# A decoder kernel: the turned maxima in another bank, the slot loop's rings, and four row scatters in the last attention turn

### What is the reference?

```python
x = _layernorm(x + _L0_attn_ref(x, ...))
x = _layernorm(x + _L0_xattn_ref(x, ctx, ctx, ...))
x = _layernorm(x + _L0_ffn_ref(x, ...))
x = _layernorm(x + _L1_attn_ref(x, ...))           # 16 heads of 16
x = _layernorm(x + _L1_xattn_ref(x, ctx, ...))     # causal softmax, 16 heads
x = _layernorm(x + _L1_ffn_ref(x, ...))            # experts

# _L1_xattn_ref
scores = jnp.einsum('bqhd,bkhd->bhqk', q, k) * SCALE
scores = jnp.where(causal[None, None, :, :], scores, -jnp.inf)
probs = jax.nn.softmax(scores, axis=-1)
y = jnp.einsum('bhqk,bkhd->bqhd', probs, v)

# _L1_ffn_ref: 16 experts, 4 for each token, and a shared part
topk_idx, tw = _route(x, router_w, bias)
h = jnp.einsum('td,edf->etf', x, gate_w)
u = jnp.einsum('td,edf->etf', x, up_w)
y = jnp.einsum('etf,efd->etd', silu(h) * u, down_w)
routed = jnp.einsum('etd,te->td', y, combine)
sh = silu(x @ sh_gate_w) * (x @ sh_up_w) @ sh_down_w
return routed + sh
```

### What does the change do?

The turned maxima go to the free half of bank 1 instead of bank 0, with the waits that this needs, and their turning and copying stand at the end of an iteration instead of the start of the next one. A slot's row numbers are copied out of the loaded tile (s_n), so the load of a later slot into that tile waits for VectorE's product (q_yc) instead of the landing of the slot's scatter. The first half's running sums and weights move one turn earlier, its positions (f_pos_) and its placement (f_place_) into the last attention turn, and its first four row scatters ahead of the last powers (ln_power) on GpSimd. The scatters mixed between slots are 14 instead of 17, the slots with two of them 5 instead of 7.

```diff
+EARLY = 4
-MIXED, PAIRED = 17, 7
+MIXED, PAIRED = 14, 5
...
+        s_n = A(YR).bitcast(I32)
...
             def load_slot(t):
                 if not t.peeled or t.b >= SR:
-                    sp.wait_ge(l_sy[t.ring(NY, SR)], 16 * (t.lap(NY, SR) + 1))
+                    wait(sp, q_yc, t, 1, back=SR)
...
+            def f_early_(t):
+                if t.b == B - 1:
+                    for i in range(EARLY):
+                        f_scatter_(i)
...
-                rounds.append([(two(ln_power(round)), 7), (two(e_final_), 7),
+                rounds.append([(two(f_early_), 7), (two(ln_power(round)), 7), (two(e_final_), 7),
...
-            for i in range(B * TOPK - MIXED):
+            for i in range(EARLY, B * TOPK - MIXED):
                 f_scatter_(i)
...
-                number = s_x[t.ring(SR)].bitcast(I32)[:, D + E + half:D + E + 1 + half]
+                number = s_n[:, t.ring(YR):t.ring(YR) + 1]
...
             def f_turn_(t):
...
+                if t.b + 2 < B:
+                    wait(pe, r_mc, turn(t.b + 2), 1)
...
             def r_turn_(t):
                 wait(pe, r_part, t, 4)
-                wait(pe, d_y.again(1), t, 1, back=2)
-                if t.b == 0:
-                    wait(pe, d_bk.again(0), turn(B - 1), 1)
-                pe.matmul(bank[0][:, 0:P], r_parts, r_ident, start=True, stop=True).then_inc(r_mp.sem, 1)
+                wait(pe, f_lc, t, 1, back=3)
+                pe.matmul(bank[1][:, D:D + P], r_parts, r_ident, start=True, stop=True).then_inc(r_mp.sem, 1)
...
                 def d_proj_(t, n=n, round=round, weight=weight):
...
+                    if n == 1 and t.b > 1:
+                        wait(pe, r_mc, turn(t.b - 2), 1)
...
                 def d_pv_(t, n=n):
...
                         wait(pe, r_exp, t, NQ)
-                        if t.b < B - 1:
-                            wait(pe, r_mc, turn(t.b + 1), 1)
-                        else:
-                            wait(pe, d_y.again(1), t, 1, back=1)
+                        wait(pe, d_y.again(1), t, 1, back=1)
...
-                rounds.append([(one(d_pT_(0)), 5), (two(r_begin_), 4), (two(r_turn_), 5), (one(d_proj_), 3),
+                rounds.append([(one(d_pT_(0)), 5), (two(r_begin_), 4), (one(d_proj_), 3),
...
-                               (two(h_fill_(1)), 6), (two(d_out_), 6), (two(f_lg_), 7), (two(h_fill_(0)), 5),
-                               (two(h_fill_(2)), 6), (two(r_next_), 3), (two(d_turn_e_), 2),
-                               (two(f_first_pos_), 7), (two(h_fill_(3)), 7)])
+                               (two(h_fill_(1)), 6), (two(f_first_pos_), 6), (two(d_out_), 6), (two(f_lg_), 7),
+                               (two(h_fill_(0)), 5),
+                               (two(h_fill_(2)), 6), (two(r_next_), 3), (two(d_turn_e_), 2), (two(r_turn_), 4),
+                               (two(h_fill_(3)), 7)])
...
-                    act.copy(r_mT[t.p], bank[0][:, 0:P]).then_inc(r_mc.sem, 1)
+                    act.copy(r_mT[t.p], bank[1][:, D:D + P]).then_inc(r_mc.sem, 1)
...
-                               (two(r_mc_), 5), (two(d_qkc_), 3), (two(h_fill_(1)), 6), (two(r_exp_(0)), 5),
+                               (two(d_qkc_), 3), (two(h_fill_(1)), 6), (two(r_exp_(0)), 5),
...
-                               (two(turned_rows), 2), (two(h_fill_(3)), 7)])
+                               (two(r_mc_), 4), (two(turned_rows), 2), (two(h_fill_(3)), 7)])
...
                     f_top_(0, 3)
                     f_take_(0, 3)
-                if t.b == HB + 7:
                     f_sums_(0)
                     f_weights_(0)
...
+            def f_first_place_(t):
+                if t.b == B - 1:
+                    dve.wait_ge(l_fc, 32)
+                    dve.wait_ge(f_pos, 1)
+                    f_place_(0)
...
-                               (two(d_y_), 6), (two(f_first_half_), 6), (two(h_first_(1)), 6)])
+                               (two(f_first_place_), 6), (two(d_y_), 6), (two(f_first_half_), 6), (two(h_first_(1)), 6)])
...
             ready(2)
-            dve.wait_ge(l_fc, 32)
-            dve.wait_ge(f_pos, 1)
-            f_place_(0)
             f_lists_(0)
...
                 wait(dve, q_w, t, 1)
+                dve.tensor_copy(s_n[:, t.ring(YR):t.ring(YR) + 1],
+                                s_x[t.ring(SR)].bitcast(I32)[:, D + E + t.p:D + E + t.p + 1])
                 dve.tensor_scalar(s_y[t.ring(YR)], bank[6 + t.p][:, 0:D], s_w[t.p], None, ALU.mult).then_inc(q_yc.sem, 1)
```

More of the change, by code:

```diff
@@ L1694, in d_out_ @@
                     wait(pe, d_atc.again(n), t, 1)
-                    if n == 0 and t.b == B - 1:
-                        wait(pe, r_mc, turn(0), 1)
-                    elif n == 0:
+                    if n == 0 and t.b < B - 1:
                         wait(pe, d_vc, turn(min(t.b + 2, B - 1)), 1)
```

### What did one profiled run look like?

One profiled execution on the slowest core, in us unless ns is written; L12 is line 12 of the kernel. 1 busy time (PEld: TensorE's weight loads), 2 busy tenths in 40 slices (PEclk: granted clock), 3 DMA queues, 4 the chain that ended last, 5 costly groups with the idle time before them and its releaser, 6 DMA issues. The chain is left out here.

```text
span 869.8 us, 22391 instructions
## 1 busy us (share of the span) xinstructions
PE 798.1 (92%) x7178; PEld 646.6 (74%) x7179; DVE 524.1 (60%) x1560; ACT 446.5 (51%) x1141; POOL 475.0 (55%) x665
## 2 busy tenths in 40 slices
PE   6989799889998999987899989999979999999995
PEld 3666589666887888775677765556968999999964
DVE  3778648838126888886677897884323333333326
ACT  2566465344417888884344433213545555555624
POOL 4988456500035555534465663577786555555545
PEclk9999999999999999999999999999999999999999
DMA  9610011100049999992511101656567656566546
GB/s 329 211 61 12 13 56 44 31 7 19 25 133 313 287 306 331 274 305 69 200 39 39 36 16 73 213 191 226 134 124 118 97 92 99 88 100 94 95 84 249
DMA packets 86937, 113.81 MB, mean 131 GB/s; under 512 B 8256, under 2 KB 77888, under 8 KB 86336
## 3 DMA queue, kind: packets, MB, share of 16 engines
q1 hardware_dynamic: 71680, 90.70, 35.0%
q0 software_dynamic: 14448, 19.34, 13.6%
q10 hardware_dynamic: 720, 2.63, 0.8%
HBM read 48.61 MB, written 64.05 MB: 130 GB/s over the span
## 5 line engine op out<-in xcount | busy, mean ns | idle before, releaser
L1116 PE MATMUL bank<-arena 128*128 (+6 forms) x964 | 266.4, 413 | 16.4 <-ACT arena L1829 8.7
L1116 PEld LDWEIGHTS bank<-arena 128*128 128x128 f32 (+1 forms) x964 | 168.2, 191 | 75.6 <-issue 43.6
L1116 PEld LDWEIGHTS bank<-arena,rows 128*128 128x128 f32 x1264 | 152.6, 191 | 6.1 <-issue 1.5
L1116 PE MATMUL bank<-arena,rows 128*128 128x128 f32 x1264 | 154.5, 275 | 0.5 <-ACT arena L2095 0.5
L2105 ACT COPY rows<-arena 128x1024 f32 x79 | 82.6, 1045 | 28.6 <-issue 24.9
L2723 DVE TENSOR_TENSOR arena<-arena,bank 128x256 f32<-128x256 f32 x79 | 33.4, 422 | 104.0 <-ACT arena L2090 104.0
L1071 POOL DMA_INDIRECT ys<-arena x39 | 60.7, 1556 | 43.7 <-DVE arena L2734 37.4
L1000 POOL DMA_INDIRECT grid<-X,arena x64 | 63.2, 988 | 25.5 <-issue 19.2
L2090 ACT ACTIVATE arena<-bank 128x256 f32<-128x256 f32 x79 | 30.4, 384 | 75.7 <-PE bank L1116 75.7
L1116 PE MATMUL bank<-xT,arena 128*128 128x128 f32 x512 | 66.9, 279 | 1.6 <-ACT xT L1799 1.6
L1116 PE MATMUL bank<-arena,inT 128*128 128x256 f32 (+1 forms) x192 | 59.6, 435 | 7.2 <-DMA arena<-in_a_w 5.6
(11 more groups left out here) (323 smaller groups left out, 1579.8 us busy)
## 6 DMA issues: line engine op xcount, KB each, us to landing
grid<-arena SPq DMA_DIRECT2D x1, 37264.0 KB, 133.6
arena<-in_f_w SPq DMA_DIRECT2D x18, 768.0 KB, 6.5
arena<-grid SPq DMA_DIRECT2D x79, 137.0 KB, 2.6
arena<-ys SPq DMA_DIRECT2D x8, 512.0 KB, 7.1
inT<-in_ctxT SPq DMA_DIRECT2D x30, 128.0 KB, 2.0
X<-in_x SPq DMA_DIRECT2D x1, 2048.0 KB, 15.6
arena<-in_c_w SPq DMA_DIRECT2D x2, 1024.0 KB, 7.2
ys<-arena SPq DMA_DIRECT2D x1, 2048.0 KB, 10.2
```

The source lines that it names most:

```text
L1116: m = pe.matmul(o, lhs[k], rhs[k], start=k == 0, stop=k == n - 1)
```

### How fast was the old version?

| | |
|---|---|
| three runs | 872.52 us median (869.63 to 872.84) |
| profiled execution | 871.62 us, span 869.8 us |
| TensorE (PE) busy | 798.1 us, 92% |
| VectorE (DVE) busy | 524.1 us, 60% |
| ScalarE (ACT) busy | 446.5 us, 51% |
| GpSimd (POOL) busy | 475.0 us, 55% |

### What did the forecast say?

The prediction saw three stretches, each paced by another engine: attention turns, the stretch between, and the slot loop. Its sum was 872.5 - 6.5 - 5.8 + 7, about 867 us, between 862 and 871.5.

### Did it help?

New time over old: 0.9919, so faster.

The changed kernel took 864.9 us, the median of 5 runs (862.82 to 866.48), against 872.52 us: a ratio of 0.9919, 95% interval 0.99 to 0.9938. It is faster by 7.6 us. The forecast was 867 us, between 862 and 871.5.

A forecast was written before the change was run, and what follows sets the result against it.

The forecast's parts named there:

- the forecast side: Whole kernel: faster by over 0.5%, chance 0.6; within 0.5% had 0.36, slower 0.04.
- the two gains: Attention turns 6.5 us less, without the wait for ScalarE's copy; slots 5.8 us less, without the wait for scatter landings.
- the cost between them: Between attention and slots: placement and four scatters delay the last turn's rows, costing 7 us.
- ten turns of 0.65 us: Attention: value products run over ScalarE's copy of the turned maxima, 6.5 us less.
- Late turns give nothing back: Late attention turns: VectorE, busy with first-half routing for 42.82 of 50 us, lets them give little back.
- The last turn's rows come late: Behind attention: placement and 5.0 us of four scatters stand ahead; rows come some 7 us later, reaching the slots.
- The slot loop: Slots: loads wait for the product, with fewer mixed scatters; nearly all TensorE idle time (3.76 and 2.05 us) returns, 5.8 us.
- GpSimd's head start of four scatters: Before the first slot: worth little, since GpSimd waits for TensorE there; no separate size in the sum.

The follow-up runs named there:

- the rings alone: Kernel before, with a slot's load waiting for the product and row numbers copied out of the tile; 17 mixed scatters kept: 873.39 us, ratio 1.0011.

### Why was the prediction right, and where its steps were off?

The time lay within the range and on the forecast side. Three sizes were off, and the account of what pays for what was incomplete. That the sum came out so near is in part luck: the two gains were put 2.4 and 2.8 us too low, the cost between them 2.3 us too low, and these misses partly cancel.

- **Main cause.** The gain is the turned maxima's move to the free half of another bank, with their turning and copying at the end of the iteration. With that move alone the kernel took 862.93 us, a ratio of 0.9882 (0.9855 to 0.9908) to the kernel before; the whole change has 0.9919 (0.99 to 0.9938). The value product no longer waits for ScalarE's copy of the maxima. The prediction counted ten turns of 0.65 us, 6.5 us. Measured were eleven turns shorter by 0.71 us each (7.96 to 7.25 us) and 1.3 us where the attention begins: 8.9 us in all with the late turns. The term was mis-sized. Its mechanism, that the product runs on without the copy, was right; whether the bank or the new place in the iteration does it, no run separates.
- **Late turns give nothing back.** The prediction said that VectorE, full with routing, would set their pace. Three late turns took 22.92 us before and 23.20 us after, and TensorE waits there 3.5 us for VectorE's row maxima, where it waited 1.4 us before. That step held.
- **The last turn's rows come late.** Forecast was 7 us, through the first half's placement and four row scatters that now stand ahead of the last powers. Measured was 7.1 us to the transposes. Putting the four scatters behind the powers took TensorE's wait for these rows from 6.15 to 1.85 us, and the time to 860.58 us (ratio 0.985, 0.9819 to 0.988). Of the change's parts, these four scatters are the one that is better left out.
- **What the prediction lacked: the clock behind that wait.** It put nothing in its sum for slower products. The granted clock fell to 0.50 while TensorE stood still, and the products behind ran slowly: 17.42 us where they took 14.55 us in a kernel that kept TensorE at work with idle products. That adds 2.2 us to the forecast 7 us: 2.9 us of slow products less the 0.7 us of the products that compute the first half's positions (0.32, 0.21 and 0.14 us), which had moved ahead. The Trainium skill says in "TensorE: Matmul & The Clock Gate", section "What's actually happening", that a gate ahead of the array halves its 2.4 GHz clock when the engine has been idle. By that rule the clock falls in the wait and stays full where the wait is filled with products; the trace agrees, with 0.50 and 1.00 in the window behind it.
- **The slot loop.** Forecast was 5.8 us back, from TensorE's idle time between 606 and 661 us of the kernel before; measured was 8.6 us (230.92 to 222.32 us). The step that failed is reading the loss from idle time. The records of one slot, 1.95, 0.38 and 1.03 us, overlap to 2.87 us in steady work, and each stop loses part of that overlap. Products in a time count it: 356 in 55 us before (606 to 661 us), 426 after (605 to 660 us), and the 70 that were missing are 9.0 us at the rate of 426 in 55 us.
- **How the parts hang together.** The prediction called GpSimd's head start of four scatters worth little, since GpSimd would wait for TensorE at the first slot. That held: GpSimd waits there 5.67 us, and with the four scatters behind the powers it is still 1.84 us early and the loop takes 223.10 us. What the prediction left out is that the loop's gain hangs on the early placement. With the rings alone the kernel took 873.39 us (ratio 1.0011, 0.9997 to 1.0024): the small stops became one of 6.5 us, where the load of the 18th slot waits for the last row scatter to land. With bank, rings and fewer mixed scatters but a late placement, it took 864.78 us (ratio 0.9901, 0.9872 to 0.993), with one such wait of 4.8 us and a loop of 230.3 us. Yet the early part mostly moves the waiting. Counted from the last value product of the attention before, GpSimd has the row scatters ahead of the first slot done some 2 us sooner (201.3 us as changed, 203.6 us with the late placement), but the loop starts 8.8 us later (204.6 against 195.8 us). From that mark the loop ends at 435.2 us in the kernel before, 427.2 us with the bank alone, 426.2 us with the late placement, 427.0 us as changed and 424.6 us without the early scatters. So as changed, rings, mixing and early placement return in the loop what they cost ahead of it, and without the early scatters they bring some 2 us more than the bank alone, though the intervals of the two (0.9819 to 0.988 and 0.9855 to 0.9908) overlap.
- **The load's old wait.** A slot's load waited for the landing of a scatter, not for the end of its record. The record of an accumulating scatter lasts 1.61 us, and its landing is 3.92 us behind its start in the chain of waits of the kernel before (637.59 us). The Trainium skill says the same in "Perfetto Trace Analysis", section "DMA Instruction — SWDGE (GPSIMD)": the profiled end is that of writing the descriptors, not of the data's movement; the trace agrees. Putting this wait back into the changed kernel cost 3.0 us in the loop (225.36 us).

### What carries over to other kernels?

A short copy that shares a bank with a product of the next step is worth a look: here the wait of some 0.65 us in each turn was about the whole of the gain. Work put ahead of the last link of a chain, to give an engine a head start, costs its time at that link and the clock behind the wait; put it right behind the link if the other engine can bear it. When a ring or a wait is loosened, look for the next wait on the same transfers, as the small stops may come back as one long stop.

### What was not expected of the hardware?

- With the four early scatters behind the powers, a wait of only 1.85 us ahead of the last transposes, with 2.31 us idle out of 6, was still followed by a granted clock of 0.52 in the next window; the products from the router to the silu of the next unit took 17.85 us (539.07 to 556.92 us).
- One long stop of the slot loop costs more than its length: the first slot behind 6.5 us of waiting (the kernel with the rings alone) ran in 5.07 us instead of 2.65 us, and behind 4.8 us (the late placement) in 5.18 us. The granted clock was 0.50 from 656 to 661 us in the first and from 648 to 653 us in the second.
- The idle product of 512 fp32 columns put into the wait takes two records and 0.87 us (13 of them 11.3 us), so a filling of 5.7 us would have needed only 6 or 7 of them.
